# Block-attention residual norm on one core: another order of loads and calls, and p added out of PSUM

## The chip, the cores and the metric

The kernel runs on one core of a Trainium2 chip. The metric is the device time of one execution in microseconds (us), lower is better.

## The reference, cut to what matters

x has 4 batches of 1024 rows and 1024 columns, all in float32. Each batch is 8 blocks of 128 rows.

```python
def reference(x, cond, rms_weight, Wk, Wo, gamma, beta):      # layer 1 of cond is the query
    block_repr = x.reshape(4, 8, 128, 1024).sum(axis=2)       # one row for each block
    keys = einsum('bnh,kh->bnk', block_repr, Wk)
    keys = keys / sqrt(mean(keys * keys, -1) + 1e-6) * rms_weight
    attn = softmax(einsum('bnh,h->bn', keys, cond[1]))
    attended = einsum('bn,bnh->bh', attn, block_repr)
    p = einsum('bh,kh->bk', attended, Wo)                     # one row for each batch
    y = x + p
    return x + (y - mean(y)) / sqrt(var(y) + 1e-6) * gamma + beta
```

## The kernel before

x is held whole in SBUF, as 32 tiles of 128 x 1024 (tile t is block t % 8 of batch t // 8). Wk and Wo are loaded into the places of x of batch 2 and of batch 3, are transposed by TensorE (PE) from there, and x of batches 2 and 3 is loaded over them afterwards. All loads and stores are issued by SP on one queue, in the order in which they stand: x of batch 0 (two halves of 2 MB), x of batch 1, Wk (four pieces of 1 MB), Wo (four pieces), x of batch 2 once all blocks of Wk are transposed, x of batch 3 once those of Wo are.

Attention runs in two chains, one for batches 0 and 1, one for 2 and 3. In each:

- `sums` (PE) adds up the rows of each block, two blocks a call; the result for the chain's 16 blocks is r. `rowsum` (ScalarE, ACT) sums each row of a tile, for the means. `r_copy` (ACT), `sums_t` (PE) and `rt_copy` (VectorE, DVE) transpose r.
- `w_block(m)` (PE) transposes block m of a weight (m 0 to 7 are Wk's, 8 to 15 Wo's) into psA (m even) or psC (m odd); `w_copy(m)` takes it to SBUF, on ACT for even m, on DVE for odd. `keys_half` and `values_half` (PE) multiply r by one half of Wk or Wo. For the second chain `keys` and `values` do it in four parts each.
- `kk_sum` (ACT), `score` (DVE), `rows` (PE), `key_rms` (ACT), `row_b` (DVE), `softmax_exp` (ACT) and `row_c` (DVE) make the softmax, on one row. `attn_col` (PE), `col_a` (DVE), `v_copy` (ACT) and `p_rows` (PE) make p of a batch, in psA for batch 0 and psB for the others; `p_copy` (ACT) copies it to SBUF (L440). `col_b`, `c_rows` and `rc_copy` make rows with beta minus p.

Then for each tile: p is added to x (`add_p`, on POOL, L314, or on DVE, L748, for the tiles in the list YD), `square` (ACT, L452) sums its squares, with the mean that `neg_mu` (POOL, L354) makes for a batch. For each group of four tiles `first_rstd` (ACT) and `stats` (DVE L781 to L790, or POOL L336 to L348) give 1 / sigma, `stat_rows` (PE) and `lt_copy` (DVE, L742) bring it into the weights LT. The out tile is X * A + C: `a_tile` (PE) makes A in psA, `mult` (DVE, L754) multiplies X by it, `c_tile` (PE) makes C in psC, `add` (DVE, L796) adds it. For the last 12 tiles (t of 20 and more) A, the product and C share one of three PSUM places; `mult` (L757) writes there, and `evac` (ACT, L467) copies the tile to SBUF in place of `add`. Two tiles are stored at a time, after `add` or `evac`.

Every engine runs its calls in an order written out by hand, with semaphore waits at the head of each call. So a call that waits holds up all that stand behind it on its engine. `a_tile(t)` waits for `mult(t - 1)`, `c_tile(t)` for `add(t - 1)`, `add(t)` for `mult(t)`; `lt_copy` is waited for by the `a_tile` of its group. `load_x(2, 0)` waits for the 16 half blocks of Wk.

Of the kernel before, what the change touches and what calls it, by code (L numbers as in the profile page):

```python
# [6 lines left out]
ALU = mybir.AluOpType  # L7
# [8 lines left out]
def bass_block_attention_residual_norm_kernel(  # L16
# [23 lines left out]
    NT = S // P  # L40
# [21 lines left out]
    with ExitStack() as ctx:  # L62
# [136 lines left out]
        YD = [0, 1, 2, 3, 4, 5, 7]  # L199
# [31 lines left out]
        def _(sp):  # L231
# [45 lines left out]
        def _(pool):  # L277
# [92 lines left out]
            add_p(16)  # L370
            neg_mu(2)
            add_p(17)
            add_p(18)
            add_p(19)
# [18 lines left out]
        def _(act):  # L393
# [88 lines left out]
            rowsum(0, 3)  # L482
            rowsum(0, 4)
# [35 lines left out]
            square(0, 6)  # L519
            square(0, 7)  # L520
            r_copy(1)
            square(1, 0)
            square(1, 1)
            square(1, 2)
            first_rstd(1)
            square(1, 3)
            square(1, 4)
            kk_sum(1)
            rowsum(2, 2)
            square(1, 5)  # L530
            key_rms(1)
            first_rstd(2)
            rowsum(2, 3)
            rowsum(2, 4)
            softmax_exp(1)
            square(1, 6)
            square(1, 7)
            first_rstd(3)
            v_copy(1)
            rowsum(2, 5)  # L540
            rowsum(2, 6)
            p_copy(2)
            rowsum(2, 7)
            rowsum(3, 0)
            rowsum(3, 1)
            square(2, 0)
            square(2, 1)
            square(2, 2)
            square(2, 3)
            first_rstd(4)  # L550
            p_copy(3)
            rowsum(3, 2)
            rowsum(3, 3)
            square(2, 4)
            rowsum(3, 4)
            rowsum(3, 5)
            rowsum(3, 6)
            rowsum(3, 7)
# [3 lines left out]
            first_rstd(5)  # L562
            square(3, 0)
# [24 lines left out]
        def _(dve):  # L588
# [160 lines left out]

            def mult(t):  # L750
# [83 lines left out]
            add(0)  # L834
            rc_copy(1)
            rt_copy(1)
# [3 lines left out]
            stats(1)  # L840
            add(2)
            score(1)
            mult(3)
            lt_copy(1)
            add(3)
            row_b(1)
            mult(4)
            row_c(1)
            add(4)
            mult(5)  # L850
            col_a(1)
# [12 lines left out]
            rc_copy(2)  # L864
            lt_copy(3)
            mult(11)
# [389 lines left out]
```

## Time and profile before

| | before |
|---|---|
| median of 3 runs | 156.66 us (156.25 to 158.99) |
| the profiled execution | 156.32 us |
| its span, first to last instruction | 154.4 us |
| PE busy | 115.0 us (74%) |
| ACT busy | 107.5 us (70%) |
| DVE busy | 106.5 us (69%) |
| POOL busy | 81.1 us (52%) |
| HBM read, written | 25.18 MB, 16.78 MB |

The profile gives what each engine did in one execution. Busy is the time in which an engine had an instruction under way; the shares are means over stages with different limits, so they are read by stage. An instruction is shown with its start, its duration, engine, line and tiles, and with what ended the idle time before it. The loads keep the queue at about 410 GB/s from 4 us until about 62 us; the stores start at 77 us. A time that is worked out below is for the span; 1.9 us lie outside it.

### The profile page before, as it was taken

The page shows a single profiled execution, that of the slowest core. Times are in us where ns is not written, and L with a number is a line of the kernel's source. Part 1 is how long each engine was busy: PE and PEld are TensorE (multiplying, and loading weights), DVE is VectorE, ACT ScalarE, POOL GpSimd, SP SyncE. Part 2 cuts the span into 40 slices and gives each one's busy share as a digit, 9 for nine tenths or more (in the row PEclk, how much of TensorE's full clock was granted, in tenths as well). Part 3 has the DMA queues.
Part 4 walks back from the last instruction along what each step waited for, and adds up shares of the span by engine and source line. Part 5 has one row for each costly group of instructions (what it writes and reads, how often), then busy time and mean ns, then how long its engine had stood idle before and what let it go on. Part 6 is the DMA issues. An engine that isn't in the chain of part 4 may idle for free.

```text
span 154.4 us, 2746 instructions
## 1 busy us (share of the span) xinstructions
PE 115.0 (74%) x961; PEld 50.8 (33%) x961; DVE 106.5 (69%) x201; ACT 107.5 (70%) x195; POOL 81.1 (52%) x96
## 2 busy tenths in 40 slices
PE   2957386879999799958898797562878776888930
PEld 1322021769999643214333342120211111132200
DVE  0134002343658449999999999999999999989930
ACT  3057983943386858796979979759999745586760
POOL 7600000000000019999999767999999999632000
PEclk9999959999999985799999999999555558599997
DMA  4999999999999999700060605544065446379997
GB/s 120 414 381 421 409 412 408 410 410 408 405 408 413 402 407 406 298 10 0 4 272 4 274 39 232 208 162 173 6 269 203 171 174 272 146 285 383 372 404 310
DMA packets 10828, 42.12 MB, mean 273 GB/s; under 512 B 552, under 2 KB 576, under 8 KB 10816
## 3 DMA queue, kind: packets, MB, share of 16 engines
q1 hardware_dynamic: 10816, 41.96, 68.4%
q8 instruction: 7, 0.11, 0.3%
q14 instruction: 5, 0.04, 0.1%
HBM read 25.18 MB, written 16.78 MB: 272 GB/s over the span
## 4 chain that ended last, share of the span: by engine, by line
issue 35%; DVE 23%; POOL 16%; PE 10%; DMA 8%; ACT 4%; SPq 1%; POOLq 0%; DVEq 0%
POOL X L314 13%; DMA X<-in_x_dram 8%; DVE X L754 7%; DVE X L796 7%; PE psC L1020 4%; PE psA L1020 3%; ACT rowjunk L402 3%; DVE psA L757 2%; DVE psC L757 2%; POOL negmu L354 2%; PE psB L981 1%; DVE psB L757 1%; ACT X L467 1%; PE psB L1020 1%; DVE LT L742 1%
## 5 line engine op out<-in xcount | busy, mean ns | idle before, releaser
L452 ACT ACTIVATE x<-X,negmu 128x1024 bf16<-128x1024 f32 x32 | 36.5, 1140 | 9.4 <-issue 7.9
L402 ACT ACTIVATE rowjunk<-X 128x1024 bf16<-128x1024 f32 x32 | 33.7, 1054 | 9.5 <-DMA X<-in_x_dram 8.8
L314 POOL TENSOR_TENSOR X<-X,WkT 128x1024 f32<-128x1024 f32 x16 | 37.2, 2354 | 1.3 <-ACT WkT L440 1.3
L354 POOL TENSOR_SCALAR negmu<-rowx,sumP 128x8 f32<-128x8 f32 x4 | 5.2, 1290 | 50.2 <-ACT Pb L440 50.2
L924 PE MATMUL psB<-X,ones 128*32 128x512 f32 x128 | 18.9, 722 | 7.9 <-DMA X<-in_x_dram 7.5
L796 DVE TENSOR_TENSOR X<-X,psC 128x1024 f32<-128x1024 f32 x20 | 24.3, 1214 | 0.5
L754 DVE TENSOR_TENSOR X<-X,psA 128x1024 f32<-128x1024 f32 x20 | 24.2, 1212 | 0.2
L1020 PE MATMUL psA<-ROWS,LT 128*128 128x512 bf16 x50 | 18.1, 450 | 8.4 <-DVE X L754 6.8
L314 POOL TENSOR_TENSOR X<-X,Pb 128x1024 f32<-128x1024 f32 x9 | 24.0, 2700 | 0.0
L1020 PE MATMUL psC<-ROWS,LT 128*128 128x512 bf16 x34 | 11.8, 433 | 3.0 <-DVE X L796 2.4
L804 DVE COPY WkT<-psC 128x512 f32<-128x512 f32 x8 | 5.2, 685 | 9.5 <-PE psC L1066 9.5
L1020 PE MATMUL psC<-ROWS_ODD,LT 128*128 128x512 bf16 x22 | 8.7, 487 | 2.8 <-DVE X L796 1.5
L1020 PEld LDWEIGHTS psA<-ROWS,LT 128*128 128x128 bf16 x50 | 3.5, 100 | 21.1 <-issue 17.2
L924 PEld LDWEIGHTS psB<-X,ones 128*32 128x32 f32 x128 | 4.3, 128 | 18.4 <-issue 11.2
L748 DVE TENSOR_TENSOR X<-X,Pb 128x1024 f32<-128x1024 f32 x7 | 10.2, 1497 | 0.0
L1066 PE MATMUL psA<-identF,X 128*128 128x128 f32 x64 | 8.6, 278 | 1.9 <-DMA X<-in_L_cond_Wk_dram 1.9
L1077 PE MATMUL psC<-ROWS 128*128 128x512 bf16 x22 | 6.4, 452 | 2.9 <-POOL ROWS L281 2.9
L941 PE MATMUL psB<-WkT,rT 128*32 128x128 f32 (+1 forms) x192 | 8.0, 311 | 0.6 <-DVE rT L641 0.6
L941 PE MATMUL psB<-WoT,rT 128*32 128x128 f32 (+1 forms) x192 | 8.0, 310 | 0.5 <-DVE WoT L804 0.5
L1066 PE MATMUL psC<-identF,X 128*128 128x128 f32 x64 | 8.3, 273 | 0.0
L1066 PEld LDWEIGHTS psA<-identF,X 128*128 128x128 f32 x64 | 7.0, 140 | 3.7 <-DMA X<-in_L_cond_Wk_dram 3.2
L475 ACT ACTIVATE WkT<-psA 128x512 f32<-128x512 f32 x8 | 4.3, 594 | 4.8 <-PE psA L1066 4.8
(153 smaller groups left out, 170.7 us busy)
## 6 DMA issues: line engine op xcount, KB each, us to landing
X<-in_x_dram SPq DMA_DIRECT2D x8, 2048.0 KB, 15.1
out_dram<-X SPq DMA_DIRECT2D x15, 1024.0 KB, 4.0
X<-in_L_cond_Wk_dram SPq DMA_DIRECT2D x4, 1024.0 KB, 19.4
X<-in_L_cond_Wo_dram SPq DMA_DIRECT2D x4, 1024.0 KB, 19.2
out_dram<-X SPq DMA_DIRECT2D x2, 512.0 KB, 4.3
x<-in_L_cond_ln_gamma_dram SPq DMA_DIRECT2D x1, 4.0 KB
x<-in_L_cond_ln_beta_dram SPq DMA_DIRECT2D x1, 4.0 KB
x<-in_cond_dram SPq DMA_DIRECT2D x1, 4.0 KB
```

The source lines that it names most:

```text
L314: pool.tensor_tensor(X[:, t * H:(t + 1) * H], X[:, t * H:(t + 1) * H], p_home[t // NT], ALU.add).then_inc(y_pool, 1)
L354: pool.tensor_scalar(negmu[:, b * NT:(b + 1) * NT], rowx[:, b * NT:(b + 1) * NT], sp, -1.0 / (H * RT), ALU.add, ALU.mult).then_inc(negmu_r ...
L402: act.activation(rowjunk[:, :], x_tile(b, j), ACT.Copy, accum_out=rowx[:, bass.ds(b * NT + j, 1)]).then_inc(rowsum_done, 1)
L452: act.activation(x2[:, j % 2, :], x_tile(b, j), ACT.Square, scale=1.0 / RT, bias=negmu[:, bass.ds(t, 1)], accum_out=sqs[:, bass.ds(t, 1)]) ...
L748: dve.tensor_tensor(x_t, x_t, p_home[t // NT], ALU.add).then_inc(y_dve, 1)
L754: dve.tensor_tensor(x_t, x_t, psA[:, :], ALU.mult).then_inc(mult_done, 1)
L757: dve.tensor_tensor(slot[:, :], x_t, slot[:, :], ALU.mult).then_inc(mult_done, 1)
L796: dve.tensor_tensor(x_t, x_t, psC[:, :], ALU.add).then_inc(final_done, 1)
L924: last = mm(psB[32 * q:32 * q + 32, 0:HALF], ones[:, 7 - i:39 - i], X[:, at:at + HALF], start=(i == 0), stop=(i == 4 * len(CHAINS[c]) - 1))
L941: last = mm(psB[32 * q:32 * q + 32, at + lo:at + lo + n], rT[:, c, :], WT[:, c, k:k + n], start=(c == 0), stop=(c == HC - 1))
L1020: last = mm(ps[:, f * HALF:(f + 1) * HALF], LT[:, j * P:(j + 1) * P], rows[:, f * HALF:(f + 1) * HALF], **group)
L1066: last = nc.tensor.transpose(ps[:, c * P:(c + 1) * P], X[:, at:at + P], identF[:, :])
```

## The change

SP issues the four loads of Wk between x of batch 0 and x of batch 1. PE, ACT, DVE and POOL get new call orders. On DVE a new call `add_q` adds p of batch 0 to six tiles (0, 1, 3, 4, 6, 7) out of psA, where `add_p` read its copy in SBUF. DVE adds p to tiles 10, 16, 28 and 29 besides, with `add_p` as before, POOL to the other 22 (before it was 25). `stats(1)`, `stats(4)` and `stats(5)` move from DVE to POOL. All other functions are unchanged.

The diff, with the parts of the order lists left out that move calls by a place or two:

```diff
         evac_done = sem("evac_done")
 
         N_CONST = 2
-        YD = [0, 1, 2, 3, 4, 5, 7]
+        YD = [0, 1, 3, 4, 6, 7, 10, 16, 28, 29]
...
-            load_x(1, 0)
-            load_x(1, 1)
-
-            for dram, at, landed in ((wk_dram, 2, wk_landed), (wo_dram, 3, wo_landed)):
+
+            def load_w(dram, at, landed):
                 for m in range(4):
                     k0 = BLOCKS[2 * m]
                     sp.dma_start(stage(at)[:, k0:k0 + 3:2, :], dram[:, k0:k0 + 3:2, :]).then_inc(landed[m], 16)
+
+            load_w(wk_dram, 2, wk_landed)
+            load_x(1, 0)
+            load_x(1, 1)
+            load_w(wo_dram, 3, wo_landed)
             sp.wait_ge(w_psum, 2 * HC)
             load_x(2, 0)
...
-            add_p(6)
+            add_p(2)
+            add_p(5)
+            add_p(8)
             neg_mu(1)
-            add_p(8)
             add_p(9)
-            add_p(10)
             add_p(11)
             add_p(12)
+            stats(1)
             add_p(13)
...
-            add_p(16)
-            neg_mu(2)
             add_p(17)
             add_p(18)
+            neg_mu(2)
...
             add_p(23)
+            stats(4)
             add_p(24)
             add_p(25)
+            stats(5)
             neg_mu(3)
             add_p(26)
             add_p(27)
-            add_p(28)
-            add_p(29)
             add_p(30)
             add_p(31)
             stats(6)
...
+            w_copy(0)
+            w_copy(2)
             rowsum(0, 4)
             rowsum(0, 5)
             rowsum(0, 6)
             rowsum(0, 7)
             rowsum(1, 0)
             rowsum(1, 1)
+            w_copy(4)
+            w_copy(6)
             rowsum(1, 2)
             rowsum(1, 3)
             r_copy(0)
+            w_copy(8)
             rowsum(1, 4)
-            w_copy(0)
             rowsum(1, 5)
-            w_copy(2)
-            w_copy(4)
-            w_copy(6)
-            w_copy(8)
+            rowsum(1, 6)
+            w_copy(10)
             kk_sum(0)
-            w_copy(10)
+            rowsum(1, 7)
+            w_copy(12)
             key_rms(0)
-            w_copy(12)
+            softmax_exp(0)
             w_copy(14)
-            softmax_exp(0)
-            rowsum(1, 6)
-            rowsum(1, 7)
+            v_copy(0)
             rowsum(2, 0)
-            v_copy(0)
             rowsum(2, 1)
             p_copy(0)
             p_copy(1)
...
+            square(3, 7)
             evac(20)
-            square(3, 7)
+            first_rstd(7)
             evac(21)
-            first_rstd(7)
...
+            def add_q(t):
+                dve.wait_ge(p_ready, 1)
+                dve.wait_ge(rowsum_done, t + 1)
+                x_t = x_tile(*divmod(t, NT))
+                dve.tensor_tensor(x_t, x_t, psA[:, :], ALU.add).then_inc(y_dve, 1)
...
             w_copy(3)
-            rt_copy(0)
             w_copy(5)
             w_copy(7)
+            rt_copy(0)
             w_copy(9)
+            w_copy(11)
             score(0)
-            w_copy(11)
             w_copy(13)
             row_b(0)
             row_c(0)
             w_copy(15)
             col_a(0)
             col_b(0, 0)
-            add_p(0)
-            add_p(1)
-            add_p(2)
+            add_q(0)
+            add_q(1)
+            add_q(3)
             rc_copy(0)
-            add_p(3)
-            add_p(4)
-            add_p(5)
+            add_q(4)
+            add_q(6)
+            col_b(0, 1)
             stats(0)
-            add_p(7)
+            add_q(7)
             lt_copy(0)
-            col_b(0, 1)
+            add_p(10)
             mult(0)
+            rt_copy(1)
             add(0)
-            rc_copy(1)
-            rt_copy(1)
             mult(1)
             add(1)
             mult(2)
-            stats(1)
+            rc_copy(1)
+            score(1)
             add(2)
...
             mult(6)
-            col_b(1, 0)
+            lt_copy(2)
             add(6)
             mult(7)
-            lt_copy(2)
+            add_p(16)
             add(7)
             mult(8)
             add(8)
             mult(9)
             add(9)
             mult(10)
+            lt_copy(3)
+            add(10)
+            mult(11)
             rc_copy(2)
-            lt_copy(3)
-            mult(11)
-            add(10)
+            add(11)
             mult(12)
-            stats(4)
+            col_b(1, 1)
+            add(12)
             mult(13)
-            add(11)
+            add_p(28)
...
+            add_p(29)
+            add(17)
             mult(18)
-            add(17)
             lt_copy(5)
-            col_b(1, 1)
             add(18)
...
-            sums(0, 2)
-            sums(0, 3)
-            sums(1, 0)
-            sums(1, 1)
-            ra_rows()
-            sums(1, 2)
-            sums(1, 3)
             w_block(0)
             w_block(1)
-            sums_t(0)
+            sums(0, 2)
+            ra_rows()
             w_block(2)
             w_block(3)
             w_block(4)
             w_block(5)
-            keys_half(0)
+            sums(0, 3)
+            sums(1, 0)
+            sums(1, 1)
             w_block(6)
             w_block(7)
+            sums(1, 2)
+            sums(1, 3)
+            sums_t(0)
             w_block(8)
             w_block(9)
+            w_block(10)
+            keys_half(0)
             keys_half(1)
-            w_block(10)
             w_block(11)
-            rows(0)
             w_block(12)
             w_block(13)
+            rows(0)
             w_block(14)
             w_block(15)
             values_half(0)
...
+            sums(3, 2)
             stat_rows(0)
-            sums(3, 2)
+            sums(3, 3)
             a_tile(0)
             c_tile(0)
-            sums(3, 3)
+            sums_t(1)
             c_rows(1)
             a_tile(1)
-            sums_t(1)
+            keys(1, 0)
+            keys(1, 1)
             c_tile(1)
-            keys(1, 0)
+            keys(1, 2)
             a_tile(2)
-            keys(1, 1)
-            keys(1, 2)
+            keys(1, 3)
...
+            c_tile(11)
             a_tile(12)
+            c_tile(12)
             a_tile(13)
-            c_tile(11)
+            c_rows(3)
+            c_tile(13)
             stat_rows(4)
...
             c_tile(21)
+            stat_rows(6)
             c_tile(22)
-            c_rows(3)
-            stat_rows(6)
+            a_tile(24)
             c_tile(23)
-            a_tile(24)
             a_tile(25)
+            stat_rows(7)
+            c_tile(24)
             a_tile(26)
-            c_tile(24)
-            stat_rows(7)
             c_tile(25)
```

## Rows read from the trace of the kernel before

**Rows 1.** Stage table: length; busy PE, PEld, DVE, ACT, POOL; PE clock, DMA, GB/s.

```profile
70.60:129.20 58.60, 44.47 (x302) 14.31 (x300) 56.35 (x102) 48.57 (x98) 55.35 (x47) 0.83 0.39 153
129.20:138.00 8.80, 6.98 (x34) 2.09 (x34) 8.19 (x10) 5.70 (x10) 5.12 (x16) 0.81 0.52 205
```

**Rows 2.** The page's groups: busy us, mean ns, idle before and what ended it.

```profile
L402 ACT ACTIVATE rowjunk<-X 128x1024 bf16<-128x1024 f32 x32 | 33.7, 1054 | 9.5 <-DMA X<-in_x_dram 8.8
L314 POOL TENSOR_TENSOR X<-X,WkT 128x1024 f32<-128x1024 f32 x16 | 37.2, 2354 | 1.3 <-ACT WkT L440 1.3
...
L314 POOL TENSOR_TENSOR X<-X,Pb 128x1024 f32<-128x1024 f32 x9 | 24.0, 2700 | 0.0
```

**Rows 3.** Timeline, 19 to 31 us: start us, us, instruction, [idle before, releaser].

```profile
19.90 3.27 PE L924 MATMUL psB<-X,ones 128*32 128x512 f32 x16 [3.20 <-DMA X<-in_x_dram]
...
25.02 1.92 PE L924 MATMUL psB<-X,ones 128*32 128x512 f32 x16 [1.41 <-DMA X<-in_x_dram]
...
27.01 0.60 ACT L412 ACTIVATE RB<-psB 128x512 f32<-128x512 f32 x1 [2.44 <-PE psB L924]
...
30.14 1.09 PE L1066 MATMUL psA<-identF,X 128*128 128x128 f32 x8 [0.16 <-DMA X<-in_L_cond_Wk_dram]
```

**Rows 4.** The loads of Wk: issues' ns, starts us; then us to landing.

```profile
L252 SPq DMA_DIRECT2D X<-in_L_cond_Wk_dram x4: 2292/2410/5695, 5.6 to 16.2; - x4
...
DMA to landing us min/median/max: 18.7/19.4/21.9
```

**Rows 5.** Timeline, 36 to 52 us.

```profile
36.95 1.09 PE L1066 MATMUL psA<-identF,X 128*128 128x128 f32 x8
...
40.59 1.95 PE L941 MATMUL psB<-WkT,rT 128*32 128x128 f32 x64
...
47.47 0.20 DVE L657 SCALAR_TENSOR_TENSOR ps<-ps,scratch 1x16 f32<-1x16 f32 x1
...
51.30 1.96 PE L941 MATMUL psB<-WoT,rT 128*32 128x128 f32 x64 [0.49 <-DVE WoT L804]
```

**Rows 6.** Timeline, 57 to 71 us.

```profile
57.09 3.50 DVE L748 TENSOR_TENSOR X<-X,Pb 128x1024 f32<-128x1024 f32 x3
...
57.17 2.34 POOL L354 TENSOR_SCALAR negmu<-rowx,sumP 128x8 f32<-128x8 f32 x1 [50.15 <-ACT Pb L440]
...
58.94 7.66 PE L924 MATMUL psB<-X,ones 128*32 128x512 f32 x48 [0.36 <-ACT Pb L440]
...
59.54 1.15 ACT L452 ACTIVATE x<-X,negmu 128x1024 bf16<-128x1024 f32 x1 [0.75 <-POOL negmu L354]
...
61.11 5.06 DVE L748 TENSOR_TENSOR X<-X,Pb 128x1024 f32<-128x1024 f32 x3
...
70.66 1.21 DVE L754 TENSOR_TENSOR X<-X,psA 128x1024 f32<-128x1024 f32 x1
```

**Rows 7.** DVE in the timeline, 94 to 138 us.

```profile
94.67 1.21 DVE L754 TENSOR_TENSOR X<-X,psA 128x1024 f32<-128x1024 f32 x1
...
96.14 1.21 DVE L796 TENSOR_TENSOR X<-X,psC 128x1024 f32<-128x1024 f32 x1
...
97.27 1.21 DVE L754 TENSOR_TENSOR X<-X,psA 128x1024 f32<-128x1024 f32 x1
...
107.63 0.15 DVE L781 TENSOR_SCALAR ps<-sqs 128x4 f32<-128x4 f32 x1
...
109.39 1.21 DVE L754 TENSOR_TENSOR X<-X,psA 128x1024 f32<-128x1024 f32 x1
...
129.22 1.21 DVE L754 TENSOR_TENSOR X<-X,psA 128x1024 f32<-128x1024 f32 x1
...
137.92 1.23 DVE L757 TENSOR_TENSOR psA<-X,psA 128x1024 f32<-128x1024 f32 x1
```

**Rows 8.** POOL in the timeline: first and last of eleven operations of one stats.

```profile
85.81 0.24 POOL L336 TENSOR_SCALAR gbd<-sqs 128x4 f32<-128x4 f32 x1
...
88.73 0.23 POOL L348 TENSOR_TENSOR SM<-gbd,SM 128x24 bf16<-128x24 f32 x1
```

More of the change, by code:

```diff
@@ L519, in _ @@
             square(0, 6)
+            r_copy(1)
             square(0, 7)
-            r_copy(1)
             square(1, 0)
+            first_rstd(1)
             square(1, 1)
             square(1, 2)
-            first_rstd(1)
             square(1, 3)
+            kk_sum(1)
             square(1, 4)
-            kk_sum(1)
-            rowsum(2, 2)
-            square(1, 5)
             key_rms(1)
             first_rstd(2)
+            square(1, 5)
+            softmax_exp(1)
+            rowsum(2, 2)
+            square(1, 6)
             rowsum(2, 3)
-            rowsum(2, 4)
-            softmax_exp(1)
-            square(1, 6)
+            v_copy(1)
             square(1, 7)
             first_rstd(3)
-            v_copy(1)
+            p_copy(2)
+            rowsum(2, 4)
             rowsum(2, 5)
             rowsum(2, 6)
-            p_copy(2)
             rowsum(2, 7)
@@ L545, in _ @@
             rowsum(3, 1)
+            p_copy(3)
             square(2, 0)
@@ L549, in _ @@
             square(2, 3)
+            square(2, 4)
+            rowsum(3, 2)
             first_rstd(4)
-            p_copy(3)
-            rowsum(3, 2)
             rowsum(3, 3)
-            square(2, 4)
             rowsum(3, 4)
-            rowsum(3, 5)
-            rowsum(3, 6)
-            rowsum(3, 7)
             square(2, 5)
@@ L562, in _ @@
             first_rstd(5)
+            rowsum(3, 5)
+            rowsum(3, 6)
+            rowsum(3, 7)
             square(3, 0)
@@ L839, in _ @@
             mult(2)
-            stats(1)
+            rc_copy(1)
+            score(1)
             add(2)
-            score(1)
+            row_b(1)
             mult(3)
             lt_copy(1)
+            row_c(1)
+            mult(4)
             add(3)
-            row_b(1)
-            mult(4)
-            row_c(1)
+            col_a(1)
+            mult(5)
             add(4)
-            mult(5)
-            col_a(1)
+            col_b(1, 0)
             add(5)
             mult(6)
-            col_b(1, 0)
+            lt_copy(2)
             add(6)
             mult(7)
-            lt_copy(2)
+            add_p(16)
             add(7)
@@ L863, in _ @@
             mult(10)
+            lt_copy(3)
+            add(10)
+            mult(11)
             rc_copy(2)
-            lt_copy(3)
-            mult(11)
-            add(10)
+            add(11)
             mult(12)
-            stats(4)
+            col_b(1, 1)
+            add(12)
             mult(13)
-            add(11)
+            add_p(28)
+            add(13)
+            mult(14)
+            add(14)
+            mult(15)
             lt_copy(4)
-            mult(14)
-            add(12)
-            mult(15)
-            add(13)
+            add(15)
             mult(16)
-            add(14)
+            add(16)
             mult(17)
-            add(15)
-            stats(5)
-            add(16)
+            add_p(29)
+            add(17)
             mult(18)
-            add(17)
             lt_copy(5)
-            col_b(1, 1)
             add(18)
@@ L897, in _ @@
             mult(25)
+            lt_copy(7)
             mult(26)
-            lt_copy(7)
             mult(27)
@@ L1142, in _ @@
             sums(3, 1)
+            sums(3, 2)
             stat_rows(0)
-            sums(3, 2)
+            sums(3, 3)
             a_tile(0)
             c_tile(0)
-            sums(3, 3)
+            sums_t(1)
             c_rows(1)
             a_tile(1)
-            sums_t(1)
+            keys(1, 0)
+            keys(1, 1)
             c_tile(1)
-            keys(1, 0)
+            keys(1, 2)
             a_tile(2)
-            keys(1, 1)
-            keys(1, 2)
+            keys(1, 3)
             c_tile(2)
-            keys(1, 3)
             values(1, 0)
-            a_tile(3)
-            stat_rows(1)
-            c_tile(3)
             rows(1)
             values(1, 1)
+            a_tile(3)
+            c_tile(3)
+            stat_rows(1)
+            values(1, 2)
             a_tile(4)
+            values(1, 3)
+            attn_col(1)
+            a_tile(5)
             c_tile(4)
-            values(1, 2)
-            values(1, 3)
-            a_tile(5)
-            attn_col(1)
+            p_rows(2)
+            c_tile(5)
             stat_rows(2)
-            c_tile(5)
             a_tile(6)
-            p_rows(2)
             c_tile(6)
@@ L1178, in _ @@
             a_tile(8)
+            c_rows(2)
+            stat_rows(3)
             c_tile(8)
-            stat_rows(3)
             a_tile(9)
@@ L1183, in _ @@
             a_tile(10)
-            c_rows(2)
             c_tile(10)
             a_tile(11)
+            c_tile(11)
             a_tile(12)
+            c_tile(12)
             a_tile(13)
-            c_tile(11)
+            c_rows(3)
+            c_tile(13)
             stat_rows(4)
             a_tile(14)
-            c_tile(12)
+            c_tile(14)
             a_tile(15)
-            c_tile(13)
+            c_tile(15)
             a_tile(16)
-            c_tile(14)
+            c_tile(16)
             a_tile(17)
-            c_tile(15)
+            c_tile(17)
             a_tile(18)
-            c_tile(16)
             stat_rows(5)
-            c_tile(17)
+            c_tile(18)
             a_tile(19)
-            c_tile(18)
             a_tile(20)
```

## The prediction, made before the changed kernel was timed

> **What bounds the kernel now.** I read first the busy table by stage, then the page's costliest groups, then the timeline from the first load to the last store. The stage table shows VectorE (DVE) busy for 56.35 of 58.60 us between the first mult and mult(19), and 8.19 of 8.80 us in the next stage [rows 1]. PE is less busy there (44.47). So from about 70 us on DVE sets the pace, with one engine close behind: POOL, 55.35 of 58.60 us, mostly add_p at 2.35 us a tile [rows 1, 2]. The part before 57 us is another matter: DVE and POOL wait there for p of batch 0, the end of a serial line: load, sums, r, keys, row arithmetic, values, p. The question is when that line ends after the change, and what DVE and POOL make of it.
>
> **Step A, the loads: p of batch 0 comes later.** Half a batch of x (2 MB) lands every 5.12 us: the halves of batch 1 are waited for at 19.90 and 25.02; the second MB of Wk is there at 30.14, again 2 x 2.56 us later [rows 3]. The queue is never empty, so the change only permutes what lands: Wk takes the places up to 25.0, x of batch 1 those at 30.1 and 35.1 (where now the last MB of Wk lands: issued at 16.2, 18.7 to 19.4 us to landing [rows 4]); Wo keeps its own, 37.7 to 45.4. Wk is thus transposed during time in which PE idles. But r of batch 0 and 1 is one chain, so keys can't start before x of batch 1 has been summed. After 35.1: two rowsums on ACT, which now stand ahead of r_copy(0), 2 x 1.17 (1054 ns and most of a read of the accumulator [rows 2]), r_copy 0.60 [rows 3]: 38.1. From there PE has a list without a gap: four transposes of r (0.7), w_block(8) to (10), three at 0.91 (four blocks stand between 36.95 and 40.59), two keys_half at 1.95 [rows 5]: 0.7 + 2.7 + 3.9, so keys end at 45.3 or 45.4, now at 40.59 + 1.95 = 42.5. That is 2.8 us later. Now 4.9 us pass before row_b starts at 47.47 [rows 5], since ACT and DVE copy Wo blocks in between. In the new order ACT has kk_sum (0.6), a rowsum (1.2), one w_copy (1.1) and key_rms (0.5), 3.4 to 3.5 in sum, and DVE's w_copy(13) ends at about the same time. So row_b starts near 48.85, **1.4 us later**. What follows (exp, row_c, w_copy(15), values_half(1), now 47.47 to 51.30 [rows 5], and p) is the same list, so p of batch 0, which DVE now uses from 57.09 [rows 6], is ready near 58.5. Bounds: 0.7 if the rowsums don't delay r_copy, 2.2 if every handover between PE, ACT and DVE costs another 0.2.
>
> **Step B, up to mult(0): part of it comes back.** Now POOL's neg_mu(0) takes 2.34 us beside DVE's add_p, and square(0,0) starts at 59.54 [rows 6]; left alone, POOL takes 0.24 for an operation as small [rows 8]. The new add_q reads p out of PSUM like mult does, and mult beside POOL's adds costs DVE 1.21 and one every 1.13, POOL an even 2.35 [rows 2, 7]. So I take 1.13 for an add_q and 0.3 for neg_mu(0). The trace has no add of p out of PSUM; its bounds are mult's 1.13 and the contended add_p's 5.06 / 3 = 1.69 [rows 6], and it is nearest to mult. p_copy(1) ends 60.2, then squares at 1.13. DVE: three add_q, rc_copy, two add_q, col_b(0,1): 58.5 + 5 x 1.13 + 0.65 + 1.0 = 65.8; stats(0) 1.76 (107.63 to 109.39 [rows 7]), add_q(7): 68.7. PE: the sums of batches 2 and 3 start 1.4 later than 58.94 and take 7.66 [rows 6]; sums(3,2) now comes ahead of stat_rows(0): 60.3 + 7.66 + 1.0 + 0.4 = 69.4. lt_copy(0) 0.35, add_p(10) 1.65: mult(0) at 71.45 against 70.66 [rows 6], **+0.8**; the added sums(3,2) costs nothing extra only since stats(0) is late anyway.
>
> POOL and DVE in one another's way: POOL's adds average 2.70 us for batches 0 and 1 and 2.35 later [rows 2]; 9 x 0.35 = 3.1 us over the four add_p of DVE that ran beside them is 0.8 for POOL each, and DVE pays 1.69 in place of 1.17 (3.50 / 3 [rows 6]). The Trainium skill ("SBUF — State Buffer", Who interferes with whom) says that a VectorE instruction with two SBUF inputs and a GpSimd instruction that reads SBUF exclude each other, and one with a single SBUF input does not. The trace agrees for add_p and mult. It speaks against the add_p that stay on DVE, (10), (16), (28) and (29); taken at its full length it is the last rival below.
>
> **Step C, mult(0) to mult(7).** 24.0 us now, 70.66 to 94.67 [rows 6, 7]. stats(1) goes to POOL (-1.76) and lt_copy(2) comes in (0.34: 96.14 - 94.67 - 1.13 [rows 7]). Against it I find about 0.6 of new waits, since a_tile(1), a_tile(2) and c_tile(1) stand behind keys on PE. Net **-0.8**.
>
> **Step D, mult(7) to mult(19).** 34.55 now [rows 7]. Out: stats(4) and (5), 2 x 1.76, and lt_copy(2) 0.34. In: add_p(16), (28), (29), 3 x 1.6 = 4.8 (bounds 1.17 and 1.69). The new order puts add(t) right behind mult(t), whose end it must wait for; that holds for four tiles without cover, now for about six: -0.3. Net **+0.6**.
>
> **Step E, mult(19) to mult(24).** 8.70 now (129.22 to 137.92 [rows 7]), five mults and one add at 1.13, two copies of 1.1 together, and some 0.8 of waiting for stat_rows(6), which stands behind c_rows(3) on PE. c_rows(3) is moved to tile 13 and stat_rows(6) ahead of c_tile(22): **-0.5**, kept below 0.8 since a_tile(24) still waits for evac(21).
>
> **Is POOL in time?** It must have stats(6) done near 136. From 58.5: 22 adds x 2.35 = 51.7, six stats up to stats(6) at 3.2 (85.81 to 88.96 [rows 8]) = 19.2, neg_mu 1.2, the four clashes 3.2, a wait of 1.5 for first_rstd(3): 135.3. Just covered, with 0.7 us to spare.
>
> **The sum.** +1.4 for p; of it 0.6 returned by mult(0); then -0.8, +0.6, -0.5: +0.1. The last stretch, mult(24) to the end, keeps its order and its 16.5 us. The profiled execution took 156.32 (span 154.4), 0.3 below the median of 156.66. So 156.4, rounded up for POOL's narrow margin to **156.5**.
>
> **Rivals.**
> - DVE alone decides (faster). If none of my waits arise, DVE from p of batch 0 to its last mult is its own work: seven add_p, 3.50 + 5.06 + 1.69 [rows 6], out; six add_q 6.8 and four add_p 6.4 in; three stats 5.3 out: -2.3. With 2 us of the 3 us that it now idles in the two stages [rows 1] gone as well and p 1.4 late: -2.9, 153.4. For it: DVE is 96% busy. Against: the new order of PE puts tiles behind keys, and three adds on DVE clash with POOL.
> - POOL becomes the bound (slower). The place is stats(6), the wait lt_copy(6) for stat_rows(6). It decides once POOL loses over 0.7 us more than I summed; at 1.7 instead of 0.8 for each clash it is 3.6 more, +2.9: 159.4. For it: neg_mu lost 2.0 us to a DVE add [rows 6]. Against: the later adds are 2.35 on average.
> - PE at half clock in the Wo stage. After 3.2 us without work, 16 matmuls of sums took 3.27 instead of 1.92 [rows 3], the lower level (1.2 GHz). The new order leaves PE idle from about 26 to 30. If the low level lasts until 38 rather than 33.5, p comes 2 us later still and half of it stays: 158 to 159.
> - The reordered loads change nothing for p (0.7 or less late): 155.5 to 156; it is inside my range.
> - DVE waits out whole POOL adds: each of the three add_p behind mult(7) then costs up to 2.35 + 1.17 = 3.5 in place of 1.6 [rows 2, 6], in all 5.7 more: up to 162. Against: three adds beside POOL took 5.06 together, not 10.
>
> **How the numbers follow.** Forecast, with the case that the loads change nothing: 0.52, own range 155.0 to 158.2. DVE alone 0.20, POOL 0.14, half clock 0.10, whole POOL adds 0.04. Faster by over 2% (about what a measurement of this kernel tells from no change) is below 153.5: over half of the DVE case and a tail of the forecast's, 0.15. Slower by 2% is above 159.8: under half of POOL's case, a third of the clock's, the last rival, 0.13. The range runs from 153.6, just above the DVE case's price, to 159.4, that of POOL's: some 0.1 is left out on either side.
>
> **What would show it.** Step A: row_b near 48.9, the first add_q near 58.5; if it starts at 57 or sooner, A is wrong. B: neg_mu(0) at 0.3, add_q near 1.2, mult(0) near 71.4. C and D: mult(7) near 94.6, mult(19) near 130, DVE's add_p near 1.7. E: mult(24) near 138 and no long wait of lt_copy(6); a wait for POOL there is the slow rival. PE's clock between 33 and 45: full by my sum, half by the third rival.

## The result, and the profile after

The changed kernel takes 160.5 us in the median of 4 runs (159.72 to 161.16) against 156.51; the ratio is 1.0259, with a 95% interval of 1.0195 to 1.0323. It is slower by 2.6%. The forecast was 156.5, with a range to 159.4 and a chance of 0.13 for "slower": the result is 4 us above the forecast and outside the range. Executions more than 1.5% above the fastest of the same kernel are left out of the ratios, and the profiled executions of e2, e3, e7 and v6 below are such. The profiled execution of the changed kernel took 159.72 us, with a span of 158.0; all positions below are from it, and are compared with the span of 154.4 before.

The head of the page, the busy line, and the lines of DVE and of PE's clock in 40 slices:

```profile
span 158.0 us, 2745 instructions
...
PE 118.4 (75%) x954; PEld 52.8 (33%) x961; DVE 107.4 (68%) x177; ACT 106.6 (67%) x195; POOL 77.9 (49%) x126
...
DVE  0133038103428609989889999999999999999930
...
PEclk9999779959999995699999999955567555699995
```

A slice is 3.95 us here, 3.86 before. DVE reaches 9 tenths in the same slice as before (the sixteenth), but has 8 in three of the next five, where it had 9. PE's clock is low in much of the last third, in nine slices against six before, and at 5 tenths in one slice where it was full before, from 31.6 to 35.6 us. That one matters below.

The timeline of the first phase, in which p of batch 0 is made (start us, us, instruction, idle before it):

```profile
30.90 2.97 PE L933 MATMUL psB<-X,ones 128*32 128x512 f32 x16 [2.67 <-DMA X<-in_x_dram]
...
33.84 1.65 PE L1075 MATMUL psA<-identF,X 128*128 128x128 f32 x8
...
36.29 1.93 PE L933 MATMUL psB<-X,ones 128*32 128x512 f32 x16
...
38.28 0.60 ACT L415 ACTIVATE RB<-psB 128x512 f32<-128x512 f32 x1
...
42.16 3.70 PE L950 MATMUL psB<-WkT,rT 128*32 128x128 f32 x128
...
49.56 0.20 DVE L660 SCALAR_TENSOR_TENSOR ps<-ps,scratch 1x16 f32<-1x16 f32 x1
...
53.39 1.47 PE L950 MATMUL psB<-WoT,rT 128*32 128x128 f32 x43
...
55.73 0.85 PE L950 MATMUL psB<-WoT,rT 128*32 128x128 f32 x21 [0.87 <-issue]
...
60.50 3.48 DVE L757 TENSOR_TENSOR X<-X,psA 128x1024 f32<-128x1024 f32 x3
60.57 0.27 POOL L357 TENSOR_SCALAR negmu<-rowx,sumP 128x8 f32<-128x8 f32 x1 [53.55 <-ACT Pb L443]
```

x of batch 1 lands its first half at 30.9. PE runs its sums in 2.97 for 16 matmuls instead of 1.92 [rows 3], w_block(6) starts at 33.84, and the second sums at 36.29 instead of the 35.1 that step A had. The first of the two rowsums starts at 36.01, behind w_copy(6), and r_copy ends at 38.88 where step A had 38.1. Keys end near 45.9, row_b starts at 49.56 against 47.47 [rows 5]. Then, inside values_half(1), PE stands still for 0.87 us after 43 of 64 passes, with no releaser; the call lasts 3.19 us from its first pass to its last, against 1.96 [rows 5]. The first add of p comes at 60.50 against 57.09 [rows 6]: 3.4 us late. The last two lines are what step B counted on: three add_q take 3.48 together, and neg_mu(0) 0.27 instead of 2.34.

The stage table over the sums and the two blocks behind them (columns as in [rows 1]):

```profile
30.90:33.87 2.97, 2.97 (x17) 0.57 (x18) 0.00 (x0) 2.94 (x6) 0.00 (x0) 0.62 1.02 408
33.87:36.29 2.42, 2.42 (x18) 2.25 (x17) 0.33 (x1) 1.64 (x4) 0.00 (x0) 0.76 1.03 410
36.29:38.30 2.01, 1.92 (x17) 0.41 (x16) 0.95 (x2) 1.98 (x5) 0.00 (x0) 1.00 1.02 408
```

The granted clock is 0.62 and then 0.76, so PE spends most of the first stretch at the lower level (1.2 GHz), after it had waited 2.67 us; from 36.3 it is full.

The second phase of the same kernel, DVE and POOL. The row at 117.46 is the second of the two adds in the row at 115.15:

```profile
68.05 8.03 POOL L317 TENSOR_TENSOR X<-X,Pb 128x1024 f32<-128x1024 f32 x3
...
71.28 2.59 DVE L751 TENSOR_TENSOR X<-X,Pb 128x1024 f32<-128x1024 f32 x1
...
73.78 1.21 DVE L763 TENSOR_TENSOR X<-X,psA 128x1024 f32<-128x1024 f32 x1
...
94.47 4.68 POOL L317 TENSOR_TENSOR X<-X,WkT 128x1024 f32<-128x1024 f32 x2
...
97.02 1.21 DVE L763 TENSOR_TENSOR X<-X,psA 128x1024 f32<-128x1024 f32 x1
...
98.15 2.08 DVE L751 TENSOR_TENSOR X<-X,WkT 128x1024 f32<-128x1024 f32 x1
...
99.12 1.25 POOL L357 TENSOR_SCALAR negmu<-rowx,sumP 128x8 f32<-128x8 f32 x1
...
115.15 5.66 POOL L317 TENSOR_TENSOR X<-X,WkT 128x1024 f32<-128x1024 f32 x2
...
115.98 2.61 DVE L751 TENSOR_TENSOR X<-X,WkT 128x1024 f32<-128x1024 f32 x1
...
117.46 3.34 POOL L317 TENSOR_TENSOR X<-X,WkT 128x1024 f32<-128x1024 f32 x1
...
124.22 10.31 POOL L317 TENSOR_TENSOR X<-X,WkT 128x1024 f32<-128x1024 f32 x4
...
128.36 1.62 DVE L751 TENSOR_TENSOR X<-X,WkT 128x1024 f32<-128x1024 f32 x1
...
133.62 1.20 DVE L763 TENSOR_TENSOR X<-X,psA 128x1024 f32<-128x1024 f32 x1
...
141.57 1.23 DVE L766 TENSOR_TENSOR psA<-X,psA 128x1024 f32<-128x1024 f32 x1
```

Milestones of DVE, with those of [rows 6, 7] beside them, and two kernels that are explained below. Each is the start of the instruction in the profiled execution.

| | before | changed | e1 | v5 |
|---|---|---|---|---|
| row_b(0) | 47.47 | 49.56 | 47.55 | 47.40 |
| first add of p | 57.09 | 60.50 | 57.17 | 57.02 |
| mult(0) | 70.66 | 73.78 | 70.45 | 69.00 |
| mult(7) | 94.67 | 97.02 | 93.68 | 92.26 |
| mult(19) | 129.22 | 133.62 | 130.29 | 127.22 |
| mult(24) | 137.92 | 141.57 | 138.23 | 135.16 |
| mult(31) | 146.74 | 150.38 | 147.04 | 143.97 |
| span | 154.4 | 158.0 | 156.6 | 151.6 |

The differences between changed and before are +3.4 at the first add, +3.1 at mult(0), +2.35 at mult(7), +4.4 at mult(19), +3.65 at mult(24) and +3.6 at the end. So there are two losses, the late p (3.4) and the stretch from mult(7) to mult(19) (2.05), and small gains between them. POOL's adds, for [rows 2]:

```profile
L317 POOL TENSOR_TENSOR X<-X,WkT 128x1024 f32<-128x1024 f32 x13 | 32.3, 2516 | 0.0
...
L317 POOL TENSOR_TENSOR X<-X,Pb 128x1024 f32<-128x1024 f32 x9 | 22.1, 2483 | 0.0
```

### The profile page after: what moved, and what is told of

Read it like the earlier page. It is cut to its first block, busy times and chain, and to the rows that moved or that the text cites. A ratio compares the mean times of both kernels' runs of the same rounds, so it can differ in the third digit from the quotient of the medians.

```text
span 158.0 us, 2745 instructions
## 1 busy us (share of the span) xinstructions
PE 118.4 (75%) x954; PEld 52.8 (33%) x961; DVE 107.4 (68%) x177; ACT 106.6 (67%) x195; POOL 77.9 (49%) x126
## 4 chain that ended last, share of the span: by engine, by line
DVE 41%; PE 20%; DMA 14%; issue 12%; ACT 5%; SPq 4%; DVEq 0%
DMA X<-in_x_dram 14%; DVE X L763 14%; DVE X L805 12%; PE psB L950 7%; SPq L250 3%; PE psA L1075 3%; DVE psA L766 3%; PE psC L1075 2%; DVE psC L766 2%; PE psB L933 2%; DVE psB L766 2%; DVE X L751 2%; PE psB L990 2%; ACT rowjunk L405 1%; ACT x L455 1%
## 5 line engine op out<-in xcount | busy, mean ns | idle before, releaser
L455 ACT ACTIVATE x<-X,negmu 128x1024 bf16<-128x1024 f32 x32 | 36.3, 1136 | 7.8 <-POOL negmu L357 6.2
L317 POOL TENSOR_TENSOR X<-X,WkT 128x1024 f32<-128x1024 f32 x13 | 32.3, 2516 | 0.0
L357 POOL TENSOR_SCALAR negmu<-rowx,sumP 128x8 f32<-128x8 f32 x4 | 2.1, 514 | 53.6 <-ACT Pb L443 53.6
L317 POOL TENSOR_TENSOR X<-X,Pb 128x1024 f32<-128x1024 f32 x9 | 22.1, 2483 | 0.0
L933 PE MATMUL psB<-X,ones 128*32 128x512 f32 x128 | 18.1, 697 | 3.7 <-DMA X<-in_x_dram 3.3
L1075 PE MATMUL psA<-identF,X 128*128 128x128 f32 x64 | 9.3, 293 | 3.7 <-DMA X<-in_L_cond_Wk_dram 3.7
L1075 PE MATMUL psC<-identF,X 128*128 128x128 f32 x64 | 9.4, 294 | 0.9 <-DVE WkT L813 0.9
L1086 PE MATMUL psC<-ROWS 128*128 128x512 bf16 x22 | 7.5, 511 | 2.9 <-POOL ROWS L284 2.9
L950 PE MATMUL psB<-WoT,rT 128*32 128x128 f32 (+1 forms) x192 | 8.7, 311 | 1.0 <-issue 0.9
L813 DVE COPY WoT<-psC 128x512 f32<-128x512 f32 x8 | 5.2, 685 | 5.2 <-PE psC L1075 5.1
L1075 PEld LDWEIGHTS psC<-identF,X 128*128 128x128 f32 x64 | 7.9, 152 | 1.5 <-DVE WkT L813 1.3
```

Source lines behind the costliest of these rows:

```text
L317: pool.tensor_tensor(X[:, t * H:(t + 1) * H], X[:, t * H:(t + 1) * H], p_home[t // NT], ALU.add).then_inc(y_pool, 1)
L455: act.activation(x2[:, j % 2, :], x_tile(b, j), ACT.Square, scale=1.0 / RT, bias=negmu[:, bass.ds(t, 1)], accum_out=sqs[:, bass.ds(t, 1)]) ...
L813: dve.tensor_copy(WT[:, 4 * h:4 * h + 4, k * P:(k + 1) * P], psC[:, h * HALF:(h + 1) * HALF].rearrange("p (c k) -> p c k", c=4)).then_inc( ...
L933: last = mm(psB[32 * q:32 * q + 32, 0:HALF], ones[:, 7 - i:39 - i], X[:, at:at + HALF], start=(i == 0), stop=(i == 4 * len(CHAINS[c]) - 1))
L950: last = mm(psB[32 * q:32 * q + 32, at + lo:at + lo + n], rT[:, c, :], WT[:, c, k:k + n], start=(c == 0), stop=(c == HC - 1))
L1075: last = nc.tensor.transpose(ps[:, c * P:(c + 1) * P], X[:, at:at + P], identF[:, :])
```

## The experiments

Two theories at first. **A**: late p carries the whole loss, whatever the second phase does. **B**: DVE would have absorbed it, and the clashes of DVE's add_p with POOL's adds are the loss. The kernel before ran beside every group of them, with medians of 157.4 to 157.7, so the ratios to it are the measure; positions are from one profiled execution each.

**e1: the old first phase under the new second phase.** The loads are those of before, and so are the calls on ACT, DVE and PE ahead of p_copy(0), col_a(0) and values_half(0):

```diff
-            load_w(wk_dram, 2, wk_landed)
             load_x(1, 0)
             load_x(1, 1)
+            load_w(wk_dram, 2, wk_landed)
             load_w(wo_dram, 3, wo_landed)
```

> The changed kernel with the loads and the call orders up to the first use of p put back to those of before; all of the second phase as changed. Theory A (late p carries the loss: it was 3.4 us later in the changed kernel): first add_q back near 57.1, mult(0) near 70.4 to 70.7, and the end some 3 to 3.5 us earlier than the changed kernel, 156.5 to 157.5. Theory B (the clashes of DVE's add_p with POOL carry it, and DVE would have absorbed an early p anyway): the end comes less than 1.5 us earlier, over 158.5.

Measured: ratio to before 1.0052 (1.0002 to 1.0102), where the changed kernel has 1.0259: 2.1%, or 3.2 us, come back. Three lines of its DVE timeline:

```profile
57.17 3.49 DVE L754 TENSOR_TENSOR X<-X,psA 128x1024 f32<-128x1024 f32 x3
...
130.29 1.20 DVE L760 TENSOR_TENSOR X<-X,psA 128x1024 f32<-128x1024 f32 x1
...
138.23 1.23 DVE L763 TENSOR_TENSOR psA<-X,psA 128x1024 f32<-128x1024 f32 x1
```

First add_q 3.33 us earlier than in the changed kernel, mult(19) 3.33 earlier, mult(24) 3.34 earlier. A shift of p goes through one to one. Theory A holds for the first phase; loads and call orders changed together there, and no run separates them. The span came only 1.4 us down in this one execution; the loss is behind the last instruction that computes. The landing times of the stores say why, first all seventeen, whose maximum was 4.4 in the changed kernel, then the last two, whose median was 4.2 there:

```profile
DMA to landing us min/median/max: 4.0/4.0/6.3
...
out_dram<-X SPq DMA_DIRECT2D x2, 512.0 KB, 5.8
```

**e2: the new first phase under the old second phase.** The reverse, with the calls ahead of the same three places in the new order.

```diff
+            load_w(wk_dram, 2, wk_landed)
             load_x(1, 0)
             load_x(1, 1)
-            load_w(wk_dram, 2, wk_landed)
             load_w(wo_dram, 3, wo_landed)
```

> The kernel before with only the new loads and the new call orders up to the first use of p. Theory A: p ready near 60.5 instead of 57.1, the end 3 to 3.5 us later than before, 159.5 to 160. Theory B: the old second phase works with less on DVE after mult(7) and absorbs part: under 2 us later, below 158.5.

Measured: 160.07 us once and 163.29 to 163.81 three times, too far apart for a ratio. The lowest is 4.3 us above the lowest of the kernel before beside it (155.79), and its first add_p stands at 60.49. It agrees with A and is no more than that; v6 below repeats the question.

**e3: add_q alone.** The kernel before, with its seven DVE adds of batch 0 (tiles 0 to 5 and 7) reading psA.

```diff
-                dve.tensor_tensor(x_t, x_t, p_home[t // NT], ALU.add).then_inc(y_dve, 1)
+                dve.tensor_tensor(x_t, x_t, psA[:, :], ALU.add).then_inc(y_dve, 1)
```

> The kernel before in which only the seven DVE adds of p of batch 0 read p out of PSUM. If the add from PSUM costs 1.13 to 1.21 and leaves POOL alone: neg_mu(0) 0.3 instead of 2.3, the seven adds 8.0 instead of 10.2, mult(0) 1 to 2 us earlier, the end 1 to 1.5 us earlier, 155 to 155.5. If the front of the second phase is set by ACT's squares and PE's sums and not by DVE: mult(0) within 0.5 of 70.7, the end the same within 0.5.

Measured: ratio 0.9879 (0.9785 to 0.9973). The first add to mult(0) takes 11.56 us instead of 13.57 [rows 6], both neg_mu 0.27. The first of the two expectations holds: the add out of PSUM is a gain of about 1.2% by itself, which the interval puts between 0.3 and 2.1%.

**e4: the four add_p of DVE cut to one column.** This leaves out p in the other columns of tiles 10, 16, 28 and 29.

```diff
-                x_t = x_tile(*divmod(t, NT))
-                dve.tensor_tensor(x_t, x_t, p_home[t // NT], ALU.add).then_inc(y_dve, 1)
+                x_t = x_tile(*divmod(t, NT))[:, 0:1]
+                dve.tensor_tensor(x_t, x_t, p_home[t // NT][:, 0:1], ALU.add).then_inc(y_dve, 1)
```

> The changed kernel with the four add_p of DVE (tiles 10, 16, 28, 29) cut to one column each: p is not added to the other columns of these tiles. It shows what the four cost in all. They took 2.6, 2.1, 2.6 and 1.6 us. If their whole length is on the path and nothing else is behind it: 8 us less, near 152. If POOL's late stats and squares catch it up: 3 to 5 us less, 155 to 157. By the undisturbed length (1.17 each) alone it would be 4.7 less.

Measured: ratio 1.0019 (0.9989 to 1.0049), 2.4% or 3.8 us below the changed kernel. In the profile mult(0) to mult(19) takes 56.9 us instead of 59.8, and first add to mult(0) 12.2 instead of 13.3: 4.0 us in sum for four instructions that had taken 8.9. The rest had not gone. The four adds of one column still took 4.8 us (one row is POOL's):

```profile
70.90 1.51 DVE L751 TENSOR_TENSOR X<-X,Pb 128x1 f32<-128x1 f32 x1
...
96.70 1.02 DVE L751 TENSOR_TENSOR X<-X,WkT 128x1 f32<-128x1 f32 x1
...
112.75 4.67 POOL L317 TENSOR_TENSOR X<-X,WkT 128x1024 f32<-128x1024 f32 x2
...
113.47 1.65 DVE L751 TENSOR_TENSOR X<-X,WkT 128x1 f32<-128x1 f32 x1
...
124.88 0.66 DVE L751 TENSOR_TENSOR X<-X,WkT 128x1 f32<-128x1 f32 x1
```

POOL's two adds from 112.75 hand over at 115.09, and the add from 113.47 ends at 115.12; the other three end within 0.04 us of the end of a POOL add too. So the cut took away the adds' own length, about 1.0 each, and left the time in which they wait for POOL, which does not depend on how much DVE has to add. Of the 4.1 us that the cut took off, 4.0 came back as time, near the 4.7 expected for the undisturbed length alone.

**e5 and e6: is PE's pause tied to the instruction stream?** 14 or 24 more warming matmuls ahead of the Wk blocks; the diff is e5's. e6 has warm(26) at this place, and warm(20) for the first warm(14).

```diff
-            warm(8)
+            warm(22)
```

> The changed kernel with 14 more warming matmuls in the second warm call, in a time in which PE waits for Wk. In three kernels with the new first phase PE stands still for 0.87 to 1.14 us inside values_half(1), each time after 43 of its 64 passes; an instruction transfer on q8 runs just before. Theory C (PE has run out of instructions, the next batch of its code is late): each added matmul moves the place by 2 passes (one matmul and one weight load in the stream stand against two passes of a float32 matmul and their load), so the gap comes near pass 15. Rival (something at that place: the copy of attn, a wait for DVE): the gap stays at pass 43. The time: within 0.5 of the changed kernel by both.

> The same with 24 more (6 in the first, 18 in the second warm call). Theory C: the place falls ahead of values_half(1), where PE waits for DVE anyway, so the gap costs nothing or little there: first add_q 0.9 to 1.3 earlier than in the changed kernel relative to row_b (9.6 to 9.9 after it instead of 10.9), the end 1 us earlier. Rival: gap at pass 43, first add_q 10.9 after row_b.

Measured: e5 1.016 (1.0083 to 1.0237), e6 1.0305 (1.0226 to 1.0383). PE's values_half(1) in e5:

```profile
53.88 2.22 PE L950 MATMUL psB<-WoT,rT 128*32 128x128 f32 x64
```

One row of 64 passes, 0.26 us over the 1.96 of [rows 5], and no pause at pass 43. In e6 the pause stands in w_block(11), ahead of the row arithmetic:

```profile
45.63 0.87 PE L1075 MATMUL psC<-identF,X 128*128 128x128 f32 x6
...
47.24 0.44 PE L1075 MATMUL psC<-identF,X 128*128 128x128 f32 x2 [0.74 <-issue]
```

In e2, the changed kernel, e4 and v6 it stands after pass 43 each time (1.14, 0.87, 0.87, 0.87 us), in none of the kernels with the old first phase. The first add came 9.87 us after row_b in e5 and 9.97 in e6, against 10.94, which is the 1.0 that the pause had cost. So it moves when matmuls are put ahead of it while the data stay the same, which speaks against the rival. The place was not the one that I had worked out (pass 15, or ahead of the call), so the rule is open. A transfer of kind "instruction" lies within 2 us before the pause in each of these profiles; but e5 has one between 52 and 53 us too, and no pause. That PE waits for code is not shown, and the cause stays open. Little is won by it, and the interval of e5 overlaps that of the changed kernel: e5 starts row_b 0.5 us later than the changed kernel, after a slower run of the sums at 30.68 (3.64 us, PE having idled 4.8), and its mult(31) stands only 0.54 earlier (149.84); in e6 the pause moved to another place on the path.

**v1: tile 10 on POOL.** e1 with add_p(10) moved from ahead of mult(0) on DVE (first lines) to POOL (last lines).

```diff
             lt_copy(0)
-            add_p(10)
...
             add_p(9)
+            add_p(10)
             add_p(11)
```

> Old first phase, new second phase, and add_p(10) on POOL instead of DVE. If the add_p beside POOL (2.5 us ahead of mult(0)) is on the path: mult(0) near 68, the end 1.5 to 2.5 us earlier than the kernel before. If POOL, now with a tile more, or the squares set what follows: mult(7) within 0.5 of 93.7 and the end equal to before.

Measured: ratio 0.9992 (0.9951 to 1.0034). mult(0) came 1.4 us earlier than in e1 and mult(7) too, but mult(19) stood at 130.10, as in e1. The gain went here (POOL, then DVE):

```profile
90.89 4.69 POOL L314 TENSOR_TENSOR X<-X,WkT 128x1024 f32<-128x1024 f32 x2
...
93.45 3.21 DVE L749 TENSOR_TENSOR X<-X,WkT 128x1024 f32<-128x1024 f32 x1
```

add_p(16) took 3.21 us in place of the 2.09 of e1. The two POOL adds that stand in the row end at 95.58, so that the second began near 93.2, just ahead of add_p(16), which ended at 96.66, 1.1 after it. Nothing had changed in the call; only what POOL was doing had.

**v3: add_q, and stats(4) and (5) on POOL.** e3 with both stats taken out of DVE's order and put into POOL's:

```diff
             add_p(23)
+            stats(4)
             add_p(24)
             add_p(25)
+            stats(5)
```

> The kernel before with add_q for its seven tiles and with stats(4) and stats(5) on POOL. add_q frees POOL of some 7 us of waits (two neg_mu of 2.3, three adds of 3.3), the two stats give it 6.4 and take 3.5 from DVE. If DVE is the bound: the end 2.5 to 4 us earlier than before, 152.5 to 154. If POOL is: lt_copy(6) waits for stats(6), the end within 1 us of the run with add_q alone.

Measured: ratio 1.0157 (1.0078 to 1.0236), slower than before, and both theories missed. The waits:

```profile
PEld ps L1020 <- POOL SM L348: 6.6, 3, 5.2
```

PE waited 6.6 us for POOL's stats, 5.2 of it in one piece, ahead of lt_copy(4). DVE, which the stats were to relieve, was busy 6.0 of 10 us from 110 to 120. Here stats(4) stands behind 17 adds on POOL and lt_copy(4) ahead of mult(14). The changed kernel has stats(4) on POOL too, with 16 adds ahead of it, but lt_copy(4) behind mult(15), and DVE does not wait for it there.

**v5: the three adds back to POOL, the two stats back to DVE.** On top of v1; the diff is DVE's order, and POOL's has add_p(16), (28) and (29) in place of stats(4) and (5):

```diff
             mult(7)
-            add_p(16)
...
             mult(13)
-            add_p(28)
+            stats(4)
...
             mult(17)
-            add_p(29)
+            stats(5)
```

> v1 (old first phase, new second phase, tile 10 on POOL) with the other three add_p beside POOL, of tiles 16, 28 and 29, given to POOL too, and stats(4) and stats(5) given back to DVE. In v1 the three add_p take DVE 7.5 us; two stats take 3.5. If the clashes are what the new order loses after mult(7): mult(7) to mult(19) in 34 us instead of 37.8, mult(19) near 126.5, the end 2.5 to 4 us earlier than the kernel before (152.5 to 154). If POOL, now with 26 tiles, is the bound: lt_copy(4) or (6) waits for it and the end is within 1 us of before.

Measured: 153.8 us, ratio 0.9806 (0.9746 to 0.9865), faster than before and than the changed kernel. Its DVE timeline, and below it POOL's adds of batches 2 and 3 (busy us, mean ns):

```profile
92.26 1.21 DVE L762 TENSOR_TENSOR X<-X,psA 128x1024 f32<-128x1024 f32 x1
...
127.22 1.21 DVE L762 TENSOR_TENSOR X<-X,psA 128x1024 f32<-128x1024 f32 x1
...
135.16 1.23 DVE L765 TENSOR_TENSOR psA<-X,psA 128x1024 f32<-128x1024 f32 x1
```

```profile
L314 POOL TENSOR_TENSOR X<-X,WkT 128x1024 f32<-128x1024 f32 x16 | 37.2, 2366 | 0.0
```

mult(7) to mult(19) takes 34.96 us against 37.78 in v1, and POOL's adds are back to 2.37 from the 2.52 of the changed kernel. Three add_p without a clash would be 3 x 1.17 = 3.5 us of work for DVE, and the two stats that took their place are 2 x 1.76 = 3.5 too. So DVE has as much work of its own as in v1, where the three add_p took 7.5 us. The 4.0 us of waiting for POOL in them are gone, and 2.8 of these came back as time. POOL with 26 tiles didn't become the bound.

**e7: step E alone.** The kernel before with c_rows(3) at tile 22 and stat_rows(6) ahead of c_tile(22).

```diff
             a_tile(22)
+            c_rows(3)
             a_tile(23)
             c_tile(21)
-            c_tile(22)
-            c_rows(3)
             stat_rows(6)
+            c_tile(22)
```

> The kernel before with c_rows(3) moved up to tile 22 and stat_rows(6) put ahead of c_tile(22) on PE, nothing else. Step E alone: mult(19) to mult(24) 8.0 us instead of 8.7, the end 0.5 earlier (0.3%). If the stores or evac set the end: the same mult(24), no gain.

Measured: 1.0004 (0.9954 to 1.0054). mult(19) to mult(24) takes 8.01 us in a profiled execution of 160.63 us, near what step E has, but a gain of 0.3% is smaller than the interval. It stays open whether it reaches the end.

**v6: v5 with the new first phase**, loads and calls as in e2.

```diff
+            load_w(wk_dram, 2, wk_landed)
             load_x(1, 0)
             load_x(1, 1)
-            load_w(wk_dram, 2, wk_landed)
             load_w(wo_dram, 3, wo_landed)
```

> The last version (old first phase, no add_p of DVE beside POOL) with the new loads and the new call orders up to the first use of p. If late p carries over one to one whatever the second phase: first add_q 3.0 to 3.4 us later than there (60 to 60.5), the last mult also 3.0 to 3.4 later (147 to 147.4), a time near that of the kernel before, 156 to 157. If DVE or POOL has room to absorb it: less than 2 us later.

Measured: 1.0019 (0.9962 to 1.0076), against 0.9806 with the old one: 2.1%, or 3.4 us. With e1 this is the second pair of kernels that differ in the first phase alone, over two different second phases; both pairs differ by 2.1%, give or take 0.8. The positions expected here were missed: in the profiled execution, of 160.1 us against a median of 158.23, the first add_q came at 61.36 and the last mult at 149.57, 4.3 and 5.6 us later than in v5. Its sums from 31.16 us took 3.59 us, at a granted clock of 0.52.

## Why the prediction was wrong

Two terms of the sum were too small. Predicted and measured, each a difference to before:

| step | predicted | measured | from |
|---|---|---|---|
| A, first add of p | +1.4 | +3.4 | 57.09 to 60.50 |
| B, up to mult(0) | -0.6 | -0.3 | 13.57 to 13.28 |
| C, up to mult(7) | -0.8 | -0.8 | 24.01 to 23.24 |
| D, up to mult(19) | +0.6 | +2.05 | 34.55 to 36.60 |
| E, up to mult(24) | -0.5 | -0.75 | 8.70 to 7.95 |
| rest | 0 | 0 | 16.5 to 16.4 |
| sum | +0.1 | +3.6 | 154.4 to 158.0 |

**A is the step that failed**, with 2.0 us. Its mechanism, that keys cannot start before x of batch 1 is summed, fits the timeline: keys start at 42.16, behind the sums, r_copy and three w_blocks. Its size missed twice; e1 and v6 put the cost of the whole new first phase at 3.2 to 3.4 us. row_b came 2.1 late and not 1.4: the first half of x of batch 1 landed 0.8 later than the row of Wk promised, PE, which had waited 2.67 us, took 2.97 us for the sums of that half, and then had to catch up two w_blocks before the second half's sums, which started at 36.3. The prediction had the lower clock only as a rival, and had nothing of it in the sum. I named 2.2 as the upper bound of this part, and it was nearly reached. Of the other 1.3, 1.2 is that values_half(1) lasted 3.19 us with PE's pause in it instead of 1.96, for which no row of before gave a hint, and which the bounds did not hold. Single executions differ here: in e4, which is the changed kernel up to this point, row_b came at 49.20 and the first add at 60.11, 1.7 and 3.0 late.

**B** was right in what add_q and neg_mu cost (1.16 an add, 0.27) and missed add_p(10): 2.59 us, not 1.65. **C** came as forecast. **E** did too, and a little better.

**D is the second miss**, with 1.45 us, and the term is the price of an add_p beside POOL. I took 1.6 from three add_p in a row (5.06 / 3). They took 2.08, 2.61 and 1.62, with 2.59 for tile 10. The profile shows how: POOL's two adds from 115.15 hand over at 117.46, DVE's add_p from 115.98 ends at 118.59, 1.13 later, and POOL's next add, from 117.46, takes 3.34. Each waits out the other's instruction. So an add_p that comes alone costs what is left of POOL's add plus its own 1.17. The rows bear this out for all five single ones. What was left of POOL's add when they started was 1.47 (tile 10), 1.00 (16), 1.48 (28), 0.5 (29) and in v1 2.1 (16); with 1.17 more this gives 2.64, 2.17, 2.65, 1.7 and 3.3, and they took 2.59, 2.08, 2.61, 1.62 and 3.21. With a POOL add of 2.35, the estimate for any other place lies between 1.2 and 3.5. POOL in turn pays 1.0 for each (3.34 against 2.35), not the 0.8 of the prediction. In a run of add_p only the first pays, and the trace of the kernel before has it, as the shortest, the median and the longest of its seven add_p in ns:

```profile
L748 DVE TENSOR_TENSOR X<-X,Pb x7: 1211/1219/2787, 57.1 to 67.9; 128x1024 f32<-128x1024 f32 x7
```

The longest, 2.79, is the first of the three that start at 61.11; the two behind it take about 1.2 each. That is why the mean over three was the wrong row for single ones. The three of step D took 6.3 us where the sum had 4.8. The Trainium skill ("SBUF — State Buffer", SBUF: two separate sides) says that the port pair which VectorE and GpSimd share is an exclusive lock: the instruction that starts first has it to its end, and the other one waits. These rows agree: the add_p from 115.98 ended 1.13 us after POOL's add, and those of one column in e4 ended with it. What a single add_p costs is a matter of where POOL's add stands, and the prediction had put 1.6 for all of them.

The rivals: the case of whole POOL adds, which I gave 0.04, was the right mechanism, with a size between it and my sum. POOL as the bound did not come: stats(6) was over at 137.7, PE asked for it at 139.2. The half clock came in part: 0.62 from 30.9 to 33.9 us and 0.76 up to 36.3, then full, where the rival had it low up to 38. DVE alone did not come in the changed kernel. v5 has a last mult 2.8 us earlier than before, and this rival had worked out 2.9; but v5 has the old first phase, no add_p on DVE and two stats more, so that the two numbers agree by chance.

Does the loss come from the first phase or from the clashes? From both, and part is hidden. The new first phase costs 3.2 to 3.4 us. Against before, the new second phase is 0.5% slower by itself (e1): in it stand the gain of add_q (e3, 1.2%), the cost of the three adds against two stats (v1 and v5 differ by 1.9% of the kernel before) and that of add_p(10) (e1 and v1 differ by 0.6%, less than their intervals). These would add up to 1.3%; the rest, some 0.8%, lies within the intervals or with the other calls that moved, and no run separates it.

## What to carry to other kernels

Before a weight is loaded ahead of an input, find which chain needs both: time won on the weight is lost if the chain starts with the input, and in this kernel a delay at the head of the saturated engine's work came out at the end one to one. An add of two SBUF tensors on DVE while POOL streams adds of its own must be priced as its length plus what is left of POOL's instruction, and POOL pays DVE's in return. Take that price from the longest single instance, not from a mean over a run. Making the add smaller does not avoid the wait (e4's adds of one column took 0.66 to 1.65 us); reading one operand out of PSUM does (add_q), and so does giving DVE the steps of stats, which have at most one operand in SBUF (0.15 to 0.20 us each). A short step that others wait for does not belong behind a row of long ones.

## What the runs showed of the hardware that was not expected

- PE paused for 0.74 to 1.14 us without a releaser, at a place that was the same in four kernels and moved when matmuls were put ahead of it. An instruction transfer ran shortly before, as it did in e5, which had no pause.
- The last two stores landed 4.2 to 4.3 us after their issue in eight profiles (median of the two) and 5.3 to 5.8 in five (e1, e4, e5, e6, v6), so that the end of one execution can move by over 1 us with the compute instructions at nearly the same places: the last mult stands at 146.74 before and at 147.04 in e1, the spans are 154.4 and 156.6. Positions of compute instructions told more than spans.
- The same wait did not always lower PE's clock. After a wait of 3.20 us for x, the same 16 matmuls took 3.27 us before (granted clock 0.58) and 1.92 us in v1 (1.00).
- A neg_mu of 0.27 us takes 2.34 and 2.29 beside DVE's runs of add_p, which is two of their 1.17 and not one; beside the single add_p(16) of the changed kernel it took 1.25.
- The same add_p(16) took 2.08, 2.09 and 3.21 us in three kernels, by what POOL had begun just before.
